# Sixteen-row solves of both halves back to back, 25 convolution taps on TensorE, 32-row merges copied by ScalarE

**Trace summary.** One profiled execution on the slowest core, in us unless ns is written; L12 is line 12 of the kernel. 1 busy time (PEld: TensorE's weight loads), 2 busy tenths in 40 slices (PEclk: granted clock), 3 DMA queues, 4 the chain that ended last, 5 costly groups with the idle time before them and its releaser, 6 DMA issues.

```text
span 505.9 us, 6724 instructions; the slowest of 8 cores (498.8 to 505.9 us)
## 1 busy us (share of the span) xinstructions
PE 410.0 (81%) x2185; PEld 318.4 (63%) x2185; DVE 314.8 (62%) x866; ACT 226.4 (45%) x610; POOL 63.7 (13%) x79
## 2 busy tenths in 40 slices
PE   3994969679866979968799879899999888895850
PEld 2463549569856637855577438587888778774520
DVE  0586596574988575483767898728420535577656
ACT  1566667755722322424477545222211554980200
POOL 7800018031004620001001100000000000001000
PEclk9987999869995975787979999999999987999595
DMA  8700000000005016666000050500000000000001
GB/s 194 243 8 3 0 0 2 1 1 1 1 1 166 0 31 118 189 104 169 1 2 0 2 166 2 165 1 1 0 1 0 1 1 2 0 2 0 1 0 41
DMA packets 22851, 20.51 MB, mean 41 GB/s; under 512 B 10523, under 2 KB 21304, under 8 KB 22304
## 3 DMA queue, kind: packets, MB, share of 16 engines
q1 hardware_dynamic: 22656, 20.04, 15.0%
q0 software_dynamic: 160, 0.04, 0.2%
HBM read 19.51 MB, written 0.56 MB: 40 GB/s over the span
## 4 chain that ended last, share of the span: by engine, by line
PE 32%; DVE 13%; ACT 6%; issue 3%; ACTq 0%; DVEq 0%
PE PS L2183 6%; PE PS L2190 6%; PE PS L1711 4%; ACT sc L1721 3%; PE PS L1693 2%; PE PS L2271 2%; PE PS L2147 2%; PE PS L2648 2%; DVE sc L1757 1%; PE PS L2263 1%; PE PS L301 1%; PE PS L1824 1%; PE PS L1702 1%; PE PS L1986 1%; PE PS L2161 1%
## 5 line engine op out<-in xcount | busy, mean ns | idle before, releaser
L2183 PE MATMUL PS<-bias,bk 128*128 128x256 f32 x128 | 34.2, 394 | 1.5 <-ACT bias L307 1.5
L2190 PE MATMUL PS<-bv,xvw 128*128 128x256 f32 x128 | 33.7, 390 | 0.0
L2224 ACT ACTIVATE xvw<-PS 128x256 f32<-128x256 f32 x32 | 12.3, 384 | 43.1 <-PE PS L2183 43.0
L2183 PEld LDWEIGHTS PS<-bias,bk 128*128 128x128 f32 x128 | 24.8, 197 | 5.4 <-ACT bias L307 2.0
L1721 ACT ACTIVATE sc<-PS,minus_max,rq 128x78 f32<-128x78 f32 x64 | 25.7, 433 | 5.6 <-DVE minus_max L1750 5.5
L2190 PEld LDWEIGHTS PS<-bv,xvw 128*128 128x128 f32 x128 | 25.1, 196 | 3.7
L2540 POOL TENSOR_TENSOR resid<-xa,bet 128x512 f32<-128x512 f32 x2 | 2.5, 1264 | 177.7 <-DVE xa L259 177.7
L1167 DVE SCALAR_TENSOR_TENSOR branch<-ywq,midw,branch 128x512 f32<-128x512 f32 x33 | 23.2, 745 | 0.2
L1711 PE MATMUL PS<-xvw,pT 128*128 128x256 f32 x80 | 20.4, 409 | 0.2 <-ACT pT L1729 0.2
L1711 PE MATMUL PS<-O,pT 128*128 128x256 f32 x80 | 18.3, 380 | 0.2 <-ACT pT L1729 0.2
L1711 PEld LDWEIGHTS PS<-xvw,pT 128*128 128x128 f32 x80 | 15.9, 205 | 3.4 <-issue 1.2
(11 more groups left out here) (481 smaller groups left out, 1054.3 us busy)
## 6 DMA issues: line engine op xcount, KB each, us to landing
bk<-in_L_xattn_Wkv SPq DMA_DIRECT2D x1, 2048.0 KB
bv<-in_L_attn_k SPq DMA_DIRECT2D x1, 2048.0 KB, 12.9
bk<-in_L_attn_kT SPq DMA_DIRECT2D x1, 2048.0 KB, 9.1
bv<-in_L_attn_v SPq DMA_DIRECT2D x1, 2048.0 KB, 11.4
bias<-biasrow SPq DMA_DIRECT2D x16, 77.0 KB, 4.5
ywq<-in_L_ffn_w1T SPq DMA_DIRECT2D x1, 1024.0 KB, 5.8
ywo<-in_L_ffn_w2T SPq DMA_DIRECT2D x1, 1024.0 KB, 9.6
ywq<-in_L_xattn_Wq SPq DMA_DIRECT2D x1, 1024.0 KB, 6.3
```

The costliest lines, as they stand in the source:

```text
L2183: m = pe.matmul(PS[:, 4 + k % 2, 0:W], bk[:, c, n * P:(n + 1) * P], xsT[:, c, half * W:(half + 1) * W], start=c == 0, stop=c == ND - 1)
L2190: m = pe.matmul(PS[:, 6 * half + i, 0:D], gl[:, k % 3, i * P:(i + 1) * P], bv[:, n, :], start=n == 0, stop=n == BC - 1)
L2224: do(act.activation(gl[:, k % 3, :], PS[:, 4 + k % 2, 0:W], ACT.Gelu), b_g)
```

**Timings so far.**

| | us |
|---|---|
| median of 3 runs (504.22 to 505.85) | 505.73 |
| the profiled execution's own time | 507.69 |
| span of its slowest core, core 5 | 505.9 |
| spans of its eight cores | 498.8 to 505.9 |
| PE busy | 410.0 (81%) |
| DVE busy | 314.8 (62%) |
| ACT busy | 226.4 (45%) |
| POOL busy | 63.7 (13%) |

**Reference program.**

```python
def dw_causal_conv(x, w):
    for t in range(K):
        y = y + xp[:, t:t + L, :] * w[:, t]

T = -einsum('bhnid,bhnjd->bhnij', kbc, kc)          # k is normalised
T = where(tri_strict, T, 0.0)
for i in range(1, c):
    T = T.at[..., i, :i].add(einsum('bhnj,bhnji->bhni', T[..., i, :], T[..., :, :i]))
T = T + eye(c)                                       # the inverse of a unit triangle
u, w = T @ vc, T @ kbc
# scan over the chunks
attn = where(mask_incl, q_i @ k_i.T, 0.0)
u_i = u_i - w_i @ S
o_i = q_i @ S + attn @ u_i
S = S + k_i.T @ u_i
```

**Modification.**

- The convolution of the first channel group with 25 taps is wholly TensorE's; the nine more scaled identities are built by GpSimd in space of `O4`. VectorE has 39 taps left of 48.
- TensorE's program up to the first level now holds `turn_back_k(1)`, all 25 taps and `products_of(1)`; `turn_v(1)` goes behind the first level.
- ScalarE's `blocks_out` is gone: VectorE turns the blocks straight out of PSUM in four transposes of 32 partitions.
- `solve(1)` begins as soon as `solve(0)` is done, with the prefix's merge of level 16 inside it. `take_kk(1)` and the products with the queries come earlier.
- The merge of level 32 goes from VectorE (`copy_predicated`) to ScalarE (`grow_blocks`). Eight placings are split 3 to 5 and not 4 to 4. GpSimd scales the own keys, ScalarE makes their negatives.

```diff
                 NL = len(LEVELS)
-                Q_BANKS = 6, 4
+                SPOTS = [(q, u_) for q in range(P // QD) for u_ in range(2)]
+                Q_BANKS = 6, 3
                 NJ = NB // 2
-                ND_L = 2
+                ND_L = 1
                 TAP_BANK = 7
...
                 mid1 = [(1, 1, k, KM, midw) for k in range(KM)]
-                others = [(0, c, k, KL, localw) for k in range(KL) for c in range(ND)] + [(1, 0, k, KM, midw) for k in range(PE_TAPS, KM)]
+                others = [(0, c, k, KL, localw) for k in range(KL) for c in range(ND)]
                 taps = [t for two in itertools.zip_longest(mid1, others) for t in two if t]
-                first_of_PE = taps.index((1, 0, PE_TAPS, KM, midw))
 
...
                             for j, at in enumerate(Q_BANKS):
-                                if j:
-                                    pe.wait_ge(tcp, of_pair(1, 0))
                                 for i in range(2):
...
                                 if own == 0:
-                                    pe.wait_ge(ex_r, 4)
                                     pe.wait_ge(ku_m, 2 * NJ)
-                                elif j == 0:
-                                    pe.wait_ge(qtc, 1)
                                 else:
-                                    pe.wait_ge(tp_c, 1)
+                                    pe.wait_ge(ku_m, 4 * NJ)
                                 for i in range(2):
...
                                 pe.wait_ge(bn_own if own else bn_c, j + 1)
+                                if with_q:
+                                    pe.wait_ge(bq_c, j + 1)
+                                else:
+                                    pe.wait_ge(qtc, NJ)
                                 if own:
-                                    pe.wait_ge(bq_c, j + 1)
-                                if with_q:
-                                    pe.wait_ge(ex_r, 8)
-                                    pe.wait_ge(ku_m, 2 * of_pair(1, j))
+                                    pe.wait_ge(tp_c, 1)
                                 for i in range(2):
...
                         turn_k(1)
-                        mid_taps(range(0, 2))
+                        turn_q()
+                        mid_taps(range(0, 4))
                         turn_back_k(0)
-                        mid_taps(range(2, 4))
+                        mid_taps(range(4, 6))
                         products_of(0, False, gp)
-                        turn_q()
-                        mid_taps(range(4, 10))
+                        mid_taps(range(6, 14))
+                        turn_back_k(1)
+                        mid_taps(range(14, 20))
                         turn_v(0)
-                        mid_taps(range(10, PE_TAPS))
-                        turn_v(1)
+                        mid_taps(range(20, KM))
+                        products_of(1, False, gp)
                         for n in range(NL):
...
                                 turn_T(0, n, j)
+                            if n == 2:
+                                products_of(1, True, kqm)
+                            for j in range(NJ):
+                                corrections(0, n, j)
                             if n == 0:
-                                turn_back_k(1)
+                                turn_v(1)
                             if n == 1:
                                 turn_back_q()
-                            for j in range(NJ):
-                                corrections(0, n, j)
-                            if n == 1:
-                                products_of(1, False, gp)
-                        products_of(1, True, kqm)
                         turn_all(0)
...
                                 do(act.activation(kn[:, duo(own, j), :, :].rearrange("p t a n -> p t (a n)"), by_tile(bank(own, j, 0)), ACT.Copy), bk_c, lag=1)
+                                if own:
+                                    act.wait_ge(t0d, 5)
+                                    act.wait_ge(t0, 3)
+                                    do(act.activation(U[:, duo(1, j), 2:4, :].rearrange("p t a n -> p t (a n)"), by_tile(bank(1, j, 0)), ACT.Copy, scale=-1.0), bn_own, lag=1)
 
...
 
-                        def blocks_out(own):
-                            act.wait_ge(gp, of_pair(own, NJ - 1))
-                            if own:
-                                act.wait_ge(sqr, 3 * NJ)
-                            for q in range(P // QD):
-                                r = slice(QD * q, QD * q + QD)
-                                dst = scratch_of(own)[r, 0:QD * BLK].rearrange("p (c u i) -> p i u c", u=2, i=NB * H)
-                                src = PS[r, NB * own:NB * own + NB, :].rearrange("p b (g n) -> p (b g) n", n=P)[:, :, QD * q:QD * q + QD].rearrange("p i (u c) -> p i u c", u=2)
-                                do(act.activation(dst, src, ACT.Copy), ex_r, lag=1)
-
                         def place(own):
...
                                 act.wait_ge(tz, 1)
-                            for q in range(2):
-                                for u_ in range(2):
-                                    do(act.activation(placed(own, q, u_), solved(own, q, u_), ACT.Copy, scale=halves[QD * q:QD * q + QD, u_:u_ + 1]), t0, lag=1)
+                            for q, u_ in SPOTS[:3]:
+                                do(act.activation(placed(own, q, u_), solved(own, q, u_), ACT.Copy, scale=halves[QD * q:QD * q + QD, u_:u_ + 1]), t0, lag=1)
 
...
                         def take_kk(own, j):
+                            act.wait_ge(ex_r, 4 * (own + 1))
                             for k in range(2):
...
                                 take_k(own, j)
+                        for j in range(NJ):
+                            take_q(j)
                         take_back_k(0)
-                        blocks_out(0)
                         for j in range(NJ):
...
                         for j in range(NJ):
-                            take_q(j)
-                        for j in range(NJ):
                             take_v(0, j)
                         place(0)
+                        take_back_k(1)
                         take_taps()
...
                                 take_T(0, n, j)
-                            if n == 0:
-                                for j in range(NJ):
-                                    take_v(1, j)
-                            if n == 2:
-                                blocks_out(1)
                             for j in range(NJ):
...
                             if n == 0:
-                                take_back_k(1)
+                                for j in range(NJ):
+                                    take_kk(1, j)
+                                for j in range(NJ):
+                                    take_v(1, j)
                             if n == 1:
...
                                     grow_blocks(0, n, j)
-                        for j in range(NJ):
-                            take_kk(1, j)
                         take_all(0)
...
                             pool.wait_ge(kf_r, 1)
-                            factors = ss[:, 0, 1, NB * H:2 * NB * H].rearrange("p (b h) -> p b h", b=NB)
+                            factors = ss[:, 1, 1, NB * H:2 * NB * H].rearrange("p (b h) -> p b h", b=NB)
                             pool.wait_ge(qtc, j + 1)
...
 
-                        def minus_own(j):
-                            pool.wait_ge(bk_c, of_pair(1, j))
-                            pool.wait_ge(t0d, 4)
-                            pool.wait_ge(t0, 4)
-                            do(pool.tensor_scalar(U[:, duo(1, j), 2:4, :], kn[:, duo(1, j), :, :], -1.0, None, ALU.mult), bn_own, lag=1)
+                        def scale_own_k(j):
+                            pool.wait_ge(kf_r, 1)
+                            pool.wait_ge(tcp, of_pair(1, j))
+                            m = two_tiles(kt[:, duo(1, j), :])
+                            do(pool.tensor_tensor(m, m, bc(ss[:, 1, 1, 2 * j * H:2 * (j + 1) * H].rearrange("p (t h) -> p t h", t=2), DH), ALU.mult), nrm_own, lag=1)
 
...
 
+                        scale_own_k(0)
+                        scale_own_k(1)
                         take_KU(0, 0)
...
                         do(pool.memset(T_own[:, :, :], 0.0), tz, lag=1)
-                        take_KU(0, 1)
                         normalise(0)
                         normalise(1)
-                        minus_own(0)
-                        minus_own(1)
+                        take_KU(0, 1)
                         take_KU(0, 2)
...
                             flat = scratch_of(own)
-                            Y, O, N, T, tmp, X_ = flat[:, 0:512], flat[:, 512:1024], flat[:, 1024:1280], flat[:, 1280:1536], flat[:, 1536:2048], flat[:, 512:576]
-                            dve.wait_ge(ex_r, 4 * (own + 1))
-                            do(dve.transpose(O, Y))
```

(94 more changed lines are left out.)

**Predicted.** The prediction took the prefix's levels, own levels and recurrence in a row as the bound: 505.7 - 0.5 (start of own levels) - 6.5 (TensorE's wait) + 0.5 (slower own-half merges) = 499.2 us, between 495.5 and 503.5.

**Effect.** New time over old: 0.9733, so faster.

| | before | after |
|---|---|---|
| median us | 505.26 | 492.06 |
| fast runs after over before | | 0.9733, 95% interval 0.9701 to 0.9764 |
| span of the slowest core, profiled | 505.9 | 489.8 |
| mean span of the eight cores | 502.6 | 488.2 |

Forecast were 6.5 us less.

A forecast was written before the change was run, and what follows sets the result against it.

The forecast's parts named there:

- Prefix's levels, the own half's and the recurrence set the end in a row: Whole kernel: the prefix's merge levels, the own half's levels and the recurrence, one after another, set the end.
- The wait for the last tap vanishes, and with slower merges in the own half the stretch loses 6.0 us: Own levels and recurrence: TensorE's 6.79 us wait for VectorE goes, -6.5 us; slower own-half merges add 0.5.
- The prefix's levels lose 9.0 us: Within and behind the prefix's levels: 9.0 us saved, against 2.0 for own products, values and merges of level 32.
- Nine taps on TensorE cost 8.0 us at 0.89 each and delay the first level by 6.5 us: Ahead of the levels: taps 8.0 us, own keys about 3, some 4.5 idle; first level 6.5 later, first solution hidden.
- The strongest way to the other side: Slow PSUM reads across banks, ScalarE's new work, own half 8 us later: 507 us; slower by over 0.3% had chance 0.07.
- What lies behind the wait keeps its length: Stretch after the turn of the branches: the prediction's sum held no term for any change there.
- the last term: Recurrence: TensorE's wait of 6.79 us for VectorE's last tap vanishes nearly whole, -6.5 us.

**Why the prediction was wrong.**

The main cause of the gain: VectorE no longer ends its convolution late. Before, TensorE stood 6.79 us for the last tap ahead of turning the branches, and then ran at half clock (granted 0.52 on the slowest core for 12 us, 1.00 now). The stretch that ends with the wait lost 6.7 us and the stretch behind it 4.6, together 11.3 of the 13.8 us that the four stretches from the first turn of keys to the next block lost. With nine taps put back on VectorE in the changed kernel, all else kept, the time was 500.9 us and not 492.1: the wait was 3.47 us, and the stretch behind 5.1 us longer again.

Step by step, means over the cores:

- *Prefix's levels, the own half's and the recurrence set the end in a row.* Right: the times fell by 13.5 us, the four stretches by 13.8. What lies behind them (321.4 us on the mean in both profiles) is not a constant, though: on cores 0 to 3 it grew from 319.6 to 321.4 us.
- *The wait for the last tap vanishes, and with slower merges in the own half the stretch loses 6.0 us.* Right: 6.7, and no wait is left.
- *The prefix's levels lose 9.0 us (blocks brought out by ScalarE, products ahead of the prefix's turn, one placing) and gain 2.0.* Right in size: 7.4 less where 7.0 were forecast, but in part by luck. The forecast has no clock here, and the clock is in it: before, the last corrections took 3.58 us, the products behind them 2.96 and the prefix's turn 2.75, at a granted clock of 0.72; in the changed kernel they take 2.05, 2.06 and 1.97 at 1.00 (core 5). That is 3.2 us of TensorE's work; how much of it the stretch got was not measured apart. The merge of level 32 takes ScalarE 1.58 us for four copies; two of VectorE's merges took 0.74 us each before.
- *Nine taps on TensorE cost 8.0 us at 0.89 each and delay the first level by 6.5 us, and the first solution stays hidden behind them.* Right in direction, too large by 1.6 us: the opening grew by 4.9. With only 16 taps on TensorE in the changed kernel it took 34.3 us, with 25 it takes 34.2, so the nine taps cost nothing there, for two reasons. With 16, TensorE waited 7.22 us for the end of a chain through the first solution, its placing by ScalarE, the own keys' copies and negatives and the copy of the taps; with 25 most of that wait is filled. The solution is then indeed hidden: it is ready at 25.5 us of the opening, and the placing begins at 27.4, behind ScalarE's copies of the values, which TensorE turns behind 20 taps. That puts the own keys' products 1.6 us later. But TensorE keeps its clock: these products take 2.06 us, and 3.79 behind the unfilled wait (granted 0.50). The forecast priced the taps at their length, less 4.5 us of idle time, and had neither the longer wait nor the clock. Against the order of the kernel before they do count: moved alone there they made the opening 3.4 us longer.
- *The strongest way to the other side: reads of PSUM across banks make the transposes slow.* It did not come: one transposition of 32x512 out of PSUM took 0.73 us (2.94 for four), against 0.71 for 128x512 out of SBUF before. The Trainium skill, "VectorE: DVE Perf Modes", section "The three transpose paths", says that VectorE turns blocks of 32 by 32 only, which is all that this solution wants; the trace's four calls of 32 partitions are of that form.
- *What lies behind the wait keeps its length.* This is the step that failed, and it lies in the size of the last term: "the wait of 6.79 us vanishes nearly whole: -6.5 us", with nothing for what follows. The stretch fell from 26.7 to 22.1 us. Two things lengthened it, and both hung on VectorE being late. First the clock: with the wait filled by products that nothing needs, in the kernel before, the same work behind it took 24.1 us, while the loads ran on at 160 GB/s. Then a second wait: VectorE, done with the taps, made two sums of 1.21 us each ahead of the state for which TensorE waited next. In the kernel with the taps put back and the wait filled the stretch took 25.6 us; with the state moved ahead of the sums 21.85. In the changed kernel the sums are over (at 144.9 us on core 5) before TensorE gets there (145.2).

The row that should have told is in the profile before: products of the state of 1.17 us behind the wait, 0.71 elsewhere in the same recurrence. The Trainium skill, "TensorE: Matmul & The Clock Gate", section "What's actually happening", says that the slow clock is the default state and that activity releases it; the trace agrees, with a granted clock of 0.52 behind ten us with 3.21 us of work, and 1.00 behind ten with 9.28 us when the wait was filled.

The 7.3 us between the forecast (-6.5) and the four stretches (-13.8) are 4.6 behind the wait, 1.6 in the opening, 0.7 in the own levels and recurrence, and 0.4 in the prefix's levels.

The two halves of the change are worth more together. On the mean of the runs compared, against the kernel before (504.8 us, mean span 500.1), the taps moved alone gave 503.3 us (mean span 1.9 us less), the new order alone, with 16 taps on TensorE, 500.4 (4.9 less), both 491.6 (12.1 less). Alone, either leaves VectorE late, by 1.32 and by 3.47 us, and either finds the stretch behind no shorter than 26.1 us.

Two things stay open. One is how much the merges of 32 as copies on ScalarE are worth by themselves: they were not put back, and the timeline gives only their lengths. What the copies leave VectorE is part of why its taps end at 142.7 us. The other is how much of the 4.6 us behind the wait reaches the end of the kernel by itself. The filling alone won 2.6 us there and 1 us of time, and the state moved ahead of the sums won 3.8 us there and 1.3 of time, because the rest became longer in both.

**What to carry to other kernels.**

Price a wait of TensorE with what follows it: compare rows of one product before and behind the wait, and if they differ by half again or more, the wait costs its length and the slow rows. Work moved onto an engine that waits in that stretch costs only what exceeds the wait, and on TensorE it can keep the clock for the products behind it, so ask first which chain ends there. When an engine comes late at a point, look at what its program does between that point and the next result that others need: here two sums of 1.21 us cost the stretch behind them 3.8. And measure the whole kernel beside the stretch: of those 3.8 us 1.3 showed in the time.

**What the runs showed of the hardware that was not expected.**

- No long wait is needed to lose the clock: waits of 1.32 and 1.89 us around 1.09 us of turns were followed by products of 1.17 us in place of 0.71.
- Cores of one run part at such a point: in the kernel before five cores took 26.1 us behind the wait and three 27.7, and with the wait filled five took 23.4 and three 25.1, from one program and the same instructions. Where both waits were gone, all eight took 21.85.
- Far from the change, the same 1357 products of the rest took from 315.6 us (TensorE busy for 260.7, granted clock 0.89) to 323.5 us (busy for 269.8, granted clock 0.87) among the cores and kernels profiled here, so a gain of one or two us can be hidden or feigned by it.
- Filling a wait can pay for its own delay: nine taps in a wait of 7.22 us put the next products off by 1.6 us and shortened them from 3.79 to 2.06.
- VectorE's transposition of 32 partitions straight out of four banks of PSUM with strides ran in 0.73 us, and took the place of ScalarE's copy of 4.22 us for the same blocks.
